# Embedding gathers of a recommendation model: slots filled with last rows ahead of bounded gathers

## The chip, the cores and the metric

The kernel runs on one core of a Trainium2 chip. The metric is the device time of one execution in microseconds (us), lower is better. A core has TensorE (matmuls), VectorE (DVE), ScalarE (ACT), GpSimd (POOL), and SyncE (SP), and 16 DMA engines. SP, ACT and GpSimd each have a DMA queue of their own.

## The reference

A DLRM-like model on a batch of 2048 samples: 26 categorical columns, each with a table of 12,500 rows of 128 floats, 13 dense features, a bottom network, all pairwise products of the 27 feature vectors, a top network.

```python
def reference(dense_x, cat_idx, emb_table, ...):
    fm = emb_table[jnp.arange(N_CAT)[None, :], cat_idx]          # 26 rows of 128 floats per sample
    h = jax.nn.relu(dense_x @ Wd1 + bd1)
    h = jax.nn.relu(h @ Wd2 + bd2)
    dense = jax.nn.relu(h @ Wdf + bdf)
    Z = jnp.concatenate([fm, dense[:, None, :]], axis=1)
    S = jnp.einsum('bie,bje->bij', Z, Z)
    iu, ju = np.triu_indices(N_CAT + 1, k=1)
    x = jnp.concatenate([S[:, iu, ju], dense], axis=-1)
    x = jax.nn.relu(x @ Wt1 + bt1)      # and so on for Wt2, Wt3, Wt4
    return jax.nn.sigmoid(x @ Wo + bo)
```

The indices come as int32. Columns 0, 2, 3, 18 and 24 are drawn from ranges that end at about 12,500; the other 21 columns are drawn from ranges that end at about 100,000. An index beyond the table reads the table's last row (12,499), so in those 21 columns about 7 of 8 samples read one and the same row.

## The kernel before

The batch is cut in 16 tiles of 128 samples, and four tiles make a chunk of 512. The networks work on a chunk, with features on the partitions; each layer's output block of 128 (or two) is a `strip`: its weights are loaded by SP into `raw`, split by ScalarE (L511) and VectorE (L447) into a high and a low part, and multiplied in three products (L618). `rest` are the strips of the layers t2, t3 and t4.

The tables lie as one array of 26 x 12,500 rows in HBM. For a tile, 26 indirect DMAs of GpSimd (L394) fetch 128 rows each, one per partition, into `gathered[:, k]`, k = tile number mod 2. VectorE has computed all row numbers at the start (L415 to L423: wrap negative ones, hold them between 0 and 12,499, add the table's first row). Before a tile's gathers GpSimd copies the tile's 26 columns of row numbers into `tile_rows` (L389), waits for its own copy, and then issues. The first two tiles are written out, the other 14 are in a loop of GpSimd; there a tile waits until `tile_flipped` says that the tile that used the slot before is no longer needed.

TensorE takes a tile in steps. `flip` 0 and 1 transpose the gathered rows (L648), and VectorE and ScalarE copy them to `feats` (L471, L552); after the second flip VectorE copies the dense features (L477) and raises `tile_flipped`. `pair` makes the products of the 27 vectors (L665), and ScalarE copies the odd half of them (L557). `regroup`, `stack` and strips of t1 follow per part.

The order of steps is written out in START (the bottom networks and the first chunk in two halves), BODY (a loop of three: `rest` of a chunk, mixed with the flips and pairs of the four tiles of the next at strips 0, 4, 8 and 11) and END (`rest` of the last chunk). In BODY, flip 0 stands before one strip, flip 1 before the next and pair before the third. Tiles 0 to 3 are flipped in START, 4 to 15 in BODY. All engines walk the same list of steps.

ScalarE first issues the DMAs of four constants (L501: biases, the identity for the transposes, the output weights), and both it and TensorE wait for all four before anything else.

## Time and profile before

| | |
|---|---|
| median of 3 runs | 705.46 us (701.57 to 709.0) |
| the profiled execution | 706.33 us, of which its span is 704.1 |
| TensorE busy | 579.4 us, 82% of the span |
| VectorE, ScalarE busy | 257.3 us (37%), 303.1 us (43%) |
| GpSimd busy | 428.3 us, 61%; nothing after 571 us |
| moved by DMA | 67.51 MB, of which 27.29 by the gathers' queue |

The span is the time from the first to the last record of the execution; the device time is a little longer. An engine's busy time doesn't count DMA issues, except for GpSimd, where an indirect DMA is an instruction whose record shows how long the engine worked at it. "Issue" in a wait is time in which the engine waited for nothing that the profile shows.

### The profile page before, as it was taken

The page shows a single profiled execution, that of the slowest core. Times are in us where ns is not written, and L with a number is a line of the kernel's source. Part 1 is how long each engine was busy: PE and PEld are TensorE (multiplying, and loading weights), DVE is VectorE, ACT ScalarE, POOL GpSimd, SP SyncE. Part 2 cuts the span into 40 slices and gives each one's busy share as a digit, 9 for nine tenths or more (in the row PEclk, how much of TensorE's full clock was granted, in tenths as well). Part 3 has the DMA queues.
Part 4 walks back from the last instruction along what each step waited for, and adds up shares of the span by engine and source line. Part 5 has one row for each costly group of instructions (what it writes and reads, how often), then busy time and mean ns, then how long its engine had stood idle before and what let it go on. Part 6 is the DMA issues. An engine that isn't in the chain of part 4 may idle for free.

```text
span 704.1 us, 15846 instructions
## 1 busy us (share of the span) xinstructions
PE 579.4 (82%) x6582; PEld 470.5 (67%) x6582; DVE 257.3 (37%) x384; ACT 303.1 (43%) x484; POOL 428.3 (61%) x437
## 2 busy tenths in 40 slices
PE   0777875448989867779989898889998987899997
PEld 0464655337877756657768787667786876688885
DVE  6443423223524223234424242345342433433331
ACT  2555633323725233345625252457352434554333
POOL 6777777777777777777767777777677730000000
PEclk9995997867999989799999998999999999999999
DMA  5443434534755545454545454546454531133330
GB/s 113 87 104 55 88 67 79 131 52 54 169 111 122 112 93 82 84 130 89 132 105 122 95 124 94 108 91 150 105 110 107 122 73 58 57 92 90 91 89 0
DMA packets 81188, 67.51 MB, mean 96 GB/s; under 512 B 9743, under 2 KB 74363, under 8 KB 81071
## 3 DMA queue, kind: packets, MB, share of 16 engines
q0 software_dynamic: 13312, 27.29, 25.4%
q1 hardware_dynamic: 67378, 39.15, 19.0%
q8 instruction: 57, 0.93, 0.5%
q10 hardware_dynamic: 434, 0.08, 0.1%
q14 instruction: 7, 0.06, 0.0%
HBM read 66.47 MB, written 0.01 MB: 94 GB/s over the span
## 4 chain that ended last, share of the span: by engine, by line
PE 52%; POOL 29%; issue 15%; ACT 1%; DMA 1%; DVE 1%; POOLq 0%; ACTq 0%
PE acc L618 43%; POOL gathered L394 29%; PE unit L665 4%; PE bank L648 4%; PE acc L628 1%; PE acc L677 1%; DMA gathered<-table,tile_rows 0%; ACT h L534 0%; DMA cat<-idx 0%; POOL tile_rows L389 0%; DVE x L463 0%; ACT x L536 0%; ACT rows L552 0%; ACT y L544 0%; ACT strip L511 0%
## 5 line engine op out<-in xcount | busy, mean ns | idle before, releaser
L394 POOL DMA_INDIRECT gathered<-table,tile_rows x416 | 422.9, 1017 | 135.0 <-issue 121.6
L618 PE MATMUL acc<-h,strip 128*128 128x512 f32 x1368 | 339.6, 407 | 6.7 <-issue 3.5
L618 PEld LDWEIGHTS acc<-h,strip 128*128 128x128 f32 x1368 | 265.5, 197 | 66.7 <-issue 4.8
L447 DVE TENSOR_TENSOR strip<-raw,strip 128x1024 fp32r<-128x1024 f32 (+1 forms) x80 | 92.3, 1155 | 298.6 <-ACT strip L511 297.3
L511 ACT ACTIVATE strip<-raw 128x1024 fp32r<-128x1024 f32 (+1 forms) x80 | 79.9, 1000 | 227.2 <-PE acc L618 227.2
L463 DVE TENSOR_TENSOR h<-whole,h 128x512 fp32r<-128x512 f32 (+1 forms) x112 | 72.8, 654 | 65.0 <-ACT h L542 65.0
L618 PE MATMUL acc<-x,strip 128*128 128x512 f32 (+1 forms) x480 | 94.4, 357 | 1.6 <-ACT h L542 1.6
L648 PE MATMUL bank<-eye,gathered 128*128 128x128 f32 x416 | 58.0, 297 | 40.7 <-DMA gathered<-table,tile_rows 36.5
L618 PEld LDWEIGHTS acc<-x,strip 128*128 128x128 f32 x480 | 79.8, 196 | 14.8 <-ACT h L542 2.4
L541 ACT ACTIVATE whole<-acc,bias 128x512 f32<-128x512 f32 (+1 forms) x112 | 72.8, 650 | 34.4 <-PE acc L618 32.0
L665 PE MATMUL unit<-feats 128*27 128x26 f32 x4096 | 53.2, 194 | 38.8 <-issue 31.6
L648 PEld LDWEIGHTS bank<-eye,gathered 128*128 128x128 f32 x416 | 52.9, 154 | 46.5 <-DMA gathered<-table,tile_rows 31.6
L665 PEld LDWEIGHTS unit<-feats 128*27 128x27 f32 x4096 | 44.3, 105 | 51.3 <-issue 43.1
L542 ACT ACTIVATE h<-acc,bias 128x512 fp32r<-128x512 f32 (+1 forms) x112 | 73.3, 655 | 0.0
L552 ACT ACTIVATE feats<-bank 128x512 f32<-128x512 f32 (+1 forms) x56 | 56.4, 1095 | 37.2 <-PE bank L648 37.1
L471 DVE COPY feats<-bank 128x512 f32<-128x512 f32 (+1 forms) x56 | 55.2, 1053 | 33.5 <-PE bank L648 33.5
L557 ACT ACTIVATE prods<-unit 128x416 f32<-128x416 f32 x16 | 8.3, 518 | 64.2 <-PE unit L665 64.2
L596 PE MATMUL acc<-wide_x,wide_w 128*128 128x512 f32 x16 | 12.0, 772 | 23.0 <-DVE wide_x L438 15.6
L596 PEld LDWEIGHTS acc<-wide_x,wide_w 128*128 128x128 f32 x16 | 4.5, 294 | 29.5 <-issue 15.6
L648 PEld LDWEIGHTS bank<-eye,prods 128*128 128x128 f32 (+1 forms) x130 | 17.5, 184 | 5.9 <-DVE rows L471 2.6
L648 PE MATMUL bank<-eye,prods 128*128 128x128 f32 (+1 forms) x130 | 19.9, 317 | 1.5 <-issue 1.5
L471 DVE COPY rows<-bank 128x104 f32<-128x104 f32 (+25 forms) x65 | 9.8, 210 | 16.1 <-PE bank L648 16.1
(35 smaller groups left out, 103.2 us busy)
## 6 DMA issues: line engine op xcount, KB each, us to landing
raw<-w_t SPq DMA_DIRECT2D x116, 256.0 KB
gathered<-table,tile_rows POOLq DMA_INDIRECT x416
raw<-w_t SPq DMA_DIRECT2D x36, 128.0 KB
raw<-w_t SPq DMA_DIRECT2D x20, 95.0 KB
raw<-w_d SPq DMA_DIRECT2D x4, 256.0 KB
feats<-xT SPq DMA_DIRECT2D x4, 104.0 KB
raw<-w_df SPq DMA_DIRECT2D x4, 64.0 KB
cat<-idx SPq DMA_DIRECT2D x1, 208.0 KB, 2.7
```

The costliest lines, as they stand in the source:

```text
L394: nc.gpsimd.indirect_dma_start(gathered[:, k, c, :], None, table, bass.IndirectOffsetOnAxis(tile_rows[:, k, c:c + 1], 0)).then_inc(gather_ ...
L447: nc.vector.tensor_tensor(strip[:, slot, 1, 0:blocks, :], raw[:, slot, 0:blocks, :], strip[:, slot, 0, 0:blocks, :].bitcast(F32), ALU.subtract
L463: nc.vector.tensor_tensor(parts[1], read, parts[0].bitcast(F32), ALU.subtract).then_inc(low_y, 1)
L471: last_read = nc.vector.tensor_copy(to, source)
L511: nc.scalar.activation(strip[:, slot, 0, 0:blocks, :], raw[:, slot, 0:blocks, :], ACT.Copy).then_inc(high_w, 1)
L541: nc.scalar.activation(whole[0:height, slot, 0:width], source, func, bias=b)
L542: nc.scalar.activation(parts[0], source, func, bias=b).then_inc(acc_read, 1)
L552: last_read = nc.scalar.activation(to, source, ACT.Copy)
L596: nc.tensor.matmul(acc[:, slot, :], wide_w[:, m * P:(m + 1) * P], wide_x[:, columns(step, p)], start=True, stop=True).then_inc(acc_done, 1)
L618: last_mm = nc.tensor.matmul(acc[:, slot, 0:width], strip[0:height, w_slot, a, k * together + m % together, :], region[0:height, b, place( ...
L648: last_t = nc.tensor.transpose(bank[0:height, number % BANKS, q * P:(q + 1) * P], source, eye[:])
L665: last_mm = nc.tensor.matmul(unit[J * s:J * s + FEATS, number % 2, v * CATS:(v + 1) * CATS], one, one[:, 0:CATS], start=True, stop=True)
```

## The change

Each slot `gathered[:, k]` is filled with the last row of each of the 26 tables before a tile's gathers: a plain DMA on ScalarE's queue reads the 26 rows for each of the 128 partitions (128 x 26 x 128 floats, 1.70 MB). The first two fills are issued ahead of the constants, the others at the pair step, after `tile_flipped`, of the tile that used the slot: 18 in all. VectorE computes row numbers in which an index held at 12,499 is raised by 2^22, beyond the array, with two more operations at the start. The gathers are given a bound and leave out rows beyond it. GpSimd's loop is gone: 416 gathers are written out, read `row_of` directly without `tile_rows`, and a tile waits for its fill (`filled`) in place of `tile_flipped`. At the end SP waits for the last fills too.

```diff
--- before.py
+++ after.py
@@ -20,6 +20,7 @@
 PARTS = [(0, HALF), (HALF, HALF)] + [(c * CHUNK, CHUNK) for c in range(1, CHUNKS)]
 TILES = B // P
 S = 4
+BEYOND = 1 << 22
 GROUPS = P // S
 UNIT = 16
 UNITS = GROUPS // UNIT
@@ -240,7 +241,6 @@
         cat = sb("cat", [P, TILES, CATS], I32)
         first_row = sb("first_row", [P, TILES, CATS], I32)
         row_of = sb("row_of", [P, TILES, CATS], U32)
-        tile_rows = sb("tile_rows", [P, 2, CATS], U32)
         y = sb("y", [1, B])
 
         bank = ctx.enter_context(nc.psum_tensor("bank", [P, BANKS, 512], F32))
@@ -253,13 +253,12 @@
         cat_in = sem("cat_in")
         raw_in = [sem("raw_in0"), sem("raw_in1")]
         gather_in = [sem("gather_in0"), sem("gather_in1")]
+        filled = [sem("filled0"), sem("filled1")]
         y_out = sem("y_out")
 
         zeroed = sem("zeroed")
         first_row_set = sem("first_row_set")
         cat_step = sem("cat_step")
-        rows_set = sem("rows_set")
-        rows_seen = sem("rows_seen")
         unit_zeroed = sem("unit_zeroed")
         wide_h = sem("wide_h")
         wide_ready = sem("wide_ready")
@@ -285,6 +284,8 @@
         wide_x_raw, wide_w_raw = feats_flat[:, 0:B], feats_flat[:, B:B + 512]
         products = [unit[:, u, 0:UNIT * CATS].rearrange("p (g i) -> p g i", i=CATS) for u in range(2)]
         wrapped = prods[:, 0:TILES, :]
+        last_row = prods[:, TILES:2 * TILES, :]
+        last_rows = table.rearrange("(c v) e -> c v e", v=VOCAB)[:, VOCAB - 1, :].partition_broadcast(P)
         block = ctx.enter_context(nc.Block())
 
         def columns(step, p):
@@ -379,31 +380,23 @@
             sp.wait_ge(acc_read, 2 + AFTER_BODY["acc"] + total(END)["acc"])
             sp.dma_start(out.rearrange("b o -> o b"), y[:]).then_inc(y_out, 16)
             sp.wait_ge(y_out, 16)
+            for k in range(2):
+                sp.wait_ge(filled[k], 16 * (TILES // 2 + 1))
 
         @block.gpsimd
         def _(pool):
             nc.gpsimd.iota(first_row[:], pattern=[[0, TILES], [VOCAB, CATS]], base=0,
                            channel_multiplier=0).then_inc(first_row_set, 1)
-            def gather(t, k, copies):
-
-                nc.gpsimd.tensor_copy(tile_rows[:, k, :], row_of[:, t, :]).then_inc(rows_set, 1)
-                pool.wait_ge(rows_set, copies)
-
-                pool.sem_inc(rows_seen, 1)
+            for t in range(TILES):
+                k = t % 2
+                if t < 2:
+                    pool.wait_ge(cat_step, 6 * (t + 1))
+                pool.wait_ge(filled[k], 16 * (t // 2 + 1))
                 for c in range(CATS):
                     nc.gpsimd.indirect_dma_start(
                         gathered[:, k, c, :], None, table,
-                        bass.IndirectOffsetOnAxis(tile_rows[:, k, c:c + 1], 0)).then_inc(gather_in[k], 16)
-
-            for k in range(2):
-
-                pool.wait_ge(cat_step, 4 * (k + 1))
-                gather(k, k, k + 1)
-            with pool.Fori(1, TILES // 2) as i:
-                for k in range(2):
-
-                    pool.wait_ge(tile_flipped, i * 2 + k - 1)
-                    gather(i * 2 + k, k, i * 2 + k + 1)
+                        bass.IndirectOffsetOnAxis(row_of[:, t, c:c + 1], 0),
+                        bounds_check=CATS * VOCAB - 1, oob_is_err=False).then_inc(gather_in[k], 16)
 
         @block.vector
         def _(dve):
@@ -415,12 +408,16 @@
             for n, tiles in enumerate((slice(0, 1), slice(1, TILES))):
                 given, kept = cat[:, tiles], wrapped[:, tiles]
                 nc.vector.tensor_scalar(kept, given, 0.0, float(VOCAB), ALU.is_lt, ALU.mult).then_inc(cat_step, 1)
-                dve.wait_ge(cat_step, 4 * n + 1)
+                dve.wait_ge(cat_step, 6 * n + 1)
                 nc.vector.tensor_tensor(kept, given, kept, ALU.add).then_inc(cat_step, 1)
-                dve.wait_ge(cat_step, 4 * n + 2)
+                dve.wait_ge(cat_step, 6 * n + 2)
                 nc.vector.tensor_scalar(kept, kept, 0.0, float(VOCAB - 1), ALU.max, ALU.min).then_inc(cat_step, 1)
-                dve.wait_ge(cat_step, 4 * n + 3)
-                nc.vector.tensor_tensor(row_of[:, tiles], kept, first_row[:, tiles], ALU.add).then_inc(cat_step, 1)
+                dve.wait_ge(cat_step, 6 * n + 3)
+                last = last_row[:, tiles]
+                nc.vector.tensor_scalar(last, kept, float(VOCAB - 1), float(BEYOND), ALU.is_ge, ALU.mult).then_inc(cat_step, 1)
+                nc.vector.tensor_tensor(kept, kept, first_row[:, tiles], ALU.add).then_inc(cat_step, 1)
+                dve.wait_ge(cat_step, 6 * n + 5)
+                nc.vector.tensor_tensor(row_of[:, tiles], kept, last, ALU.add).then_inc(cat_step, 1)
             for k in range(2):
                 nc.vector.memset(raw[:, k], 0.0).then_inc(low_w, 1)
             dve.sem_inc(low_y, 1)
@@ -497,6 +494,8 @@
         @block.scalar
         def _(act):
             act.sem_inc(acc_read, 2)
+            for k in range(2):
+                act.dma_start(gathered[:, k], last_rows).then_inc(filled[k], 16)
             for to, given in ((bias, biases), (eye, ident), (wo_s, wo), (bo_s, bo)):
                 act.dma_start(to[:], given).then_inc(constants_in, 16)
             act.wait_ge(constants_in, 16 * 4)
@@ -552,6 +551,9 @@
                                     last_read = nc.scalar.activation(to, source, ACT.Copy)
                                 last_read.then_inc(odd_bank_read, 1)
                     if kind == "pair":
+                        number = p.base["tile"] + p.local["tile"]
+                        act.wait_ge(tile_flipped, p.at("tile"))
+                        act.dma_start(gathered[:, (number - 1) % 2], last_rows).then_inc(filled[(number - 1) % 2], 16)
                         for u in range(1, UNITS, 2):
                             act.wait_ge(unit_done, p.at("unit", u + 1))
                             nc.scalar.activation(unit_target(step[2], u), products[1], ACT.Copy
```

On GpSimd, whose program stands here in its order, the two tiles ahead of the loop and the loop's body were these before (L389 is the copy, L394 the gathers):

```order
L389 COPY tile_rows<-row_of 128x26 [waits cat_step]
L394 DMA gathered<-table,tile_rows 128x128 [waits rows_set]
L394 DMA gathered<-table,tile_rows 128x128 x25
...
L389 ISA [waits tile_flipped]
L389 COPY tile_rows<-row_of 128x26
L390 REGISTER_ALU
L394 DMA gathered<-table,tile_rows 128x128 [waits rows_set]
L394 DMA gathered<-table,tile_rows 128x128 x25
```

and are these now, for the first four tiles (L396 is the gathers' line in the changed kernel):

```order
L396 DMA gathered<-table,row_of 128x128 [waits filled0,cat_step]
L396 DMA gathered<-table,row_of 128x128 x25
L396 DMA gathered<-table,row_of 128x128 [waits filled1,cat_step]
L396 DMA gathered<-table,row_of 128x128 x25
L396 DMA gathered<-table,row_of 128x128 [waits filled0]
L396 DMA gathered<-table,row_of 128x128 x25
L396 DMA gathered<-table,row_of 128x128 [waits filled1]
L396 DMA gathered<-table,row_of 128x128 x25
```

The copies and the loop are gone, and a tile's first gather waits for a fill.

On ScalarE at the start of its program, now:

```order
L498 DMA gathered<-table 128x26x128 x2
L500 DMA bias<-biases 128x29
L500 DMA eye<-ident 128x128
L500 DMA wo_s<-wo 128x2
L500 DMA bo_s<-bo 1x1
L510 ACT_TABLE_LOAD [waits raw_in0]
L510 ACTIVATE strip<-raw 128x1024 [waits constants_in]
```

The two fills stand ahead of the four constants, which came first before; the rest is as it was.

On ScalarE in the loop, at the pair step of the first tile (`whole` and `h` are the results of the strip ahead, `prods` the products that TensorE makes in this step), now:

```order
L540 ACTIVATE whole<-acc,bias 128x512 [waits low_y]
L541 ACTIVATE h<-acc,bias 128x512
L555 ISA
L556 DMA gathered<-table 128x26x128 [waits tile_flipped]
L558 ISA
L559 ACTIVATE prods<-unit 128x416 [waits unit_done]
```

Before, the copy of the products followed the strip's results directly; now the fill's issue, with its wait for `tile_flipped`, stands between.

## Rows read from the trace of the kernel before

**Rows 1.** The page's part 4, the chain of waits by engine

```profile
PE 52%; POOL 29%; issue 15%; ACT 1%; DMA 1%; DVE 1%; POOLq 0%; ACTq 0%
```

**Rows 2.** TensorE's waits: line, releaser, us in total, times, longest

```profile
PE bank L648 <- DMA gathered<-table,tile_rows: 36.5, 5, 14.7
```

**Rows 3.** Timeline of TensorE: start, length, engine, line, operation, idle before

```profile
112.47 3.67 PE L648 MATMUL bank<-eye,gathered 128*128 128x128 f32 x16 [8.46 <-DMA gathered<-table,tile_rows]
147.94 4.84 PE L648 MATMUL bank<-eye,gathered 128*128 128x128 f32 x26 [14.72 <-DMA gathered<-table,tile_rows]
285.86 3.67 PE L648 MATMUL bank<-eye,gathered 128*128 128x128 f32 x16 [6.48 <-DMA gathered<-table,tile_rows]
```

**Rows 4.** Timeline of GpSimd: first gather, a change of tile, the eighth tile's end

```profile
5.54 1.13 POOL L394 DMA_INDIRECT gathered<-table,tile_rows  x1 [0.94 <-POOL tile_rows L389]
...
109.73 0.21 POOL L389 COPY tile_rows<-row_of 128x26 uint32 x1
110.75 0.97 POOL L394 DMA_INDIRECT gathered<-table,tile_rows  x1 [0.81 <-POOL tile_rows L389]
...
282.46 0.94 POOL L394 DMA_INDIRECT gathered<-table,tile_rows  x1 [0.30 <-issue]
...
284.43 0.97 POOL L394 DMA_INDIRECT gathered<-table,tile_rows  x1 [0.81 <-POOL tile_rows L389]
```

**Rows 5.** Groups by line: count, busy us, mean ns, idle before and releasers

```profile
L394 POOL DMA_INDIRECT gathered<-table,tile_rows x416 | 422.9, 1017 | 135.0 <-issue 121.6 <-POOL tile_rows L389 13.1 <-DVE feats L477 0.3
```

**Rows 6.** Timeline: ends of flips (VectorE L477), and flips of tiles 11, 15

```profile
87.81 0.29 DVE L477 COPY feats<-dense 128x128 f32<-128x128 f32 x1
...
354.19 0.30 DVE L477 COPY feats<-dense 128x128 f32 x1
...
434.12 1.91 PE L648 MATMUL bank<-eye,gathered 128*128 128x128 f32 x16
...
499.31 0.31 DVE L477 COPY feats<-dense 128x128 f32 x1
...
575.56 1.91 PE L648 MATMUL bank<-eye,gathered 128*128 128x128 f32 x16
```

**Rows 7.** DMA queues: packets, MB, share of 16 engines; one load's KB, landing

```profile
q0 software_dynamic: 13312, 27.29, 25.4%
q1 hardware_dynamic: 67378, 39.15, 19.0%
...
cat<-idx SPq DMA_DIRECT2D x1, 208.0 KB, 2.7
```

**Rows 8.** The gathers' queue in 431.9 to 433.15 and in 400.25 to 401.5 us

```profile
q0 software_dynamic: 32, 0.07, 18.9%
...
q0 software_dynamic: 34, 0.07, 49.6%
```

**Rows 9.** Timeline: ScalarE's and TensorE's first work

```profile
13.21 1.28 ACT L511 ACT_TABLE_LOAD   x1 [13.21 <-DMA raw<-w_d]
...
15.58 1.19 PE L596 MATMUL acc<-wide_x,wide_w 128*128 128x512 f32 x2 [15.58 <-DVE wide_x L438]
```

**Rows 10.** Issues of weight loads by SP: ns min/median/max, first and last start

```profile
L364 SPq DMA_DIRECT2D raw<-w_t x112: 367/422/1562, 175.4 to 684.4; - x112
```

**Rows 11.** Timeline of ScalarE around the pair step of tile 8

```profile
357.90 0.68 ACT L542 ACTIVATE h<-acc,bias 128x512 fp32r<-128x512 f32 x1
...
362.47 0.52 ACT L557 ACTIVATE prods<-unit 128x416 f32<-128x416 f32 x1 [3.89 <-PE unit L665]
...
369.61 1.06 ACT L511 ACTIVATE strip<-raw 128x1024 fp32r<-128x1024 f32 x1 [6.62 <-PE acc L618]
```

**Rows 12.** Stretches: us, busy us (instructions) of PE, PEld, DVE, ACT, POOL, PEclk, DMA, GB/s

```profile
112.50:124.00 11.50, 9.98 (x207) 9.55 (x207) 6.32 (x9) 6.04 (x8) 8.98 (x9) 0.78 0.31 50
148.00:162.00 14.00, 9.35 (x288) 8.44 (x289) 3.95 (x6) 4.32 (x5) 10.65 (x12) 0.74 0.38 52
...
302.00:700.00 398.00, 364.86 (x3738) 296.31 (x3739) 146.12 (x210) 178.69 (x276) 202.30 (x201) 0.97 0.43 97
```

## Prediction

> **What bounds the kernel now.** I read the chain of waits first. 29% of it is GpSimd at the gathers, the rest mostly TensorE [rows 1], and in order of time the GpSimd part comes first: up to 285.9 us the chain is GpSimd issuing one gather after another, after that it is TensorE. The table of waits gives the price: TensorE stood idle 36.5 us in 5 waits for gathered rows [rows 2], the last of them ending at 285.86 us [rows 3]. GpSimd's own rows show why: a gather takes 0.94 us and 0.30 us pass before the next [rows 4]. Over all 416 the mean is 1.017 us, the excess being lengthened ones, and the idle time from issue is 0.29 us each [rows 5]. A tile is 26 gathers, so it takes 26 x (1.017 + 0.30) = 34.2 us, called T below. Between two tiles 1.02 us pass, from the end of a gather at 109.73, where the copy of the indices starts, to the next at 110.75 [rows 4]; 0.30 would do, so the copy and the wait for it cost 0.72 us a tile. Eight tiles take from 5.54 to 284.43 us, 34.9 us each, which is T plus that. The gather is bound by its issue, not by its transfer: the engines of the DMA spend only 25.4% on it [rows 7].
>
> After 286 us TensorE sets the pace, but not by much. In the loop a gather may start only when the slot's last tile was flipped; that happens at 354.5 us for tile 8, and tile 11 is wanted at 434.12; the next iteration has 499.6 and 575.56 [rows 6]. The two gathers between these points have 79.6 and 75.9 us.
>
> **What the change does, in terms.**
>
> *Gathers.* Of 26 columns, 21 are drawn from up to about 100,000 and held at 12,499, so 7/8 of their rows are left out: 21/26 x 7/8 = 71% of all rows. The trace has no gather with a bound on its index, so its duration must be bounded. From below: an instruction of GpSimd that writes next to nothing, the copy of 128x26, takes 0.22 us [rows 4], so 0.945 could fall to about 0.22 where nearly all is skipped. From above: the test is added for each of 128 indices and the skipped ones still cost what they did; with nothing saved it is 0.945 plus the test, for which the nearest row is again that copy, a walk over the indices, at up to 0.22 for 26 a partition. I take between: half of 0.945 goes with the rows written, so a mean gather is 0.945 x (1 - 0.5 x 0.71) = 0.61 us, with 0.07 of lengthening and 0.30 to the next 0.98, and T = 25.6 us. It is a choice between 0.22 and 1.17, on the ground that 128 rows written one by one are the only thing in this instruction that can take 0.9 us when the copy takes 0.22.
>
> The Trainium skill speaks against it: "DMA: Bandwidth & Descriptors", in its anatomy of a GpSimd DMA, calls descriptor generation small and variable, and says that many descriptors can be emitted before the incremental cost shows. By that rule T stays at 34.2 us; it is the first rival below.
>
> *Program written out.* No copy, no wait for it, no loop end: 0.72 us less per tile, T alone counts.
>
> *Fills.* A slot's fill is 128 x 26 rows of 512 bytes, 208 rows for each of 16 DMA engines. Bound from below by the weight loads: 19.0% of 16 x 704.1 us for 39.15 MB is 28 ns for 512 bytes [rows 7], so 5.8 us. From above by gathers of columns in which nearly all indices are the same row: a stretch of 1.25 us with 144 rows (18 of its 34 packets carry 8 rows each, the others are the semaphore's) has 49.6%, 69 ns a row, against 30 ns (18.9%, 128 rows) in a stretch with a column that is not held [rows 8]; that gives 14.4 us. All reads of a fill are of 26 rows only, which speaks for 69, but the engines can be at different rows, which speaks for 28. I take 40 ns: 8.3 us. The load of the indices lands 2.7 us after its start [rows 7], so a fill takes F = 11 us (8.5 to 17.1). It stands before the gathers of the slot, where nothing stood.
>
> *Where it is issued.* ScalarE issues the fill at the pair step. With a strip between, as in the whole loop, it is free for that at 358.6 us, 4.1 us after the flip [rows 6, 11]. So from flip to gather there are 15 us in the loop. Issuing itself takes ScalarE about the 0.42 us of a weight load's on SP [rows 10]; it waits 3.89 us there now and 6.62 after the next copy [rows 11], so that is covered, up to some 10 us. Queued behind it is the copy of the products, on which TensorE waits only two units later.
>
> *The start.* The two first fills stand in ScalarE's queue ahead of the constants, without which neither TensorE nor ScalarE's first split can begin. Now ScalarE begins at 13.21 and TensorE at 15.58 us [rows 9]. If a queue is served in order, the constants land after both fills: 0.8 + 2 x 8.3 + 2.7 = 20 us, 7 us later than 13.2 (2 to 19 at the bounds). TensorE's whole program moves by that. GpSimd begins at 0.8 + 11 = 11.8 us in place of 5.5.
>
> *Two more DVE operations* at 0.2 us each in the path to the first gather lie under the fill, and cost nothing.
>
> **The sum.** Without its waits TensorE would end at 704.1 - 36.5 = 667.6 us. Plus the later start, 7. Then the requirements on T, on the time line without waits: tile 7 is wanted at 285.86 - 36.5 = 249.3 (+7); GpSimd has it at 11.8 + 8 x 25.6 + 2 = 218.6, in time. (The 2 us are the landing: from the end of the last gather at 283.40 to TensorE's start at 285.86 it is 2.5 now [rows 3, 4], and fewer rows are in flight.) Tile 3 is the tight one: it is wanted at 147.94 - 23.2 = 124.7 (+7), and its slot is flipped at 88.1 (+7) [rows 3, 6], with no strip between flip and fill there, so 11 + 25.6 + 2 = 38.6 us stand against 36.6: a wait of 2 us. In the loop 15.1 + 2 x 25.6 + 2 = 68.3 is under 79.6 and 75.9. Span: 676.6. The granted clock is 0.74 to 0.78 after waits that end at 112.47 and 147.94, and 0.97 from 302 us on [rows 3, 12]: 11.5 x 0.19 + 14 x 0.23 = 5.4 us are lost there, of which I count 3 as regained. That makes 673.6, 30.5 less than this execution's span of 704.1. The device time of that execution is 706.33, the median shown 705.46, 0.9 less; so 675.
>
> **Rivals.**
>
> *The gather takes as long as before.* T = 34.2. Tile 7 comes at 11.8 + 273.6 + 2 = 287.4, against 249.3: the chain through GpSimd ends where it did, and the sum is 667.6 + 38.1 = 705.7; the 0.72 us saved eight times pay for the fill. But in the loop 15.1 + 68.4 + 2 = 85.5 us stand against 79.6 and 75.9: 5.9 and 9.6 us of waits on tiles 11 and 15. Span 721, time about 722 (715 with F 8.5, 740 with 17). For it: each gather lasts 0.94 to 0.95 us whatever its column. That row can't tell, as all of them write 128 rows. This is the case that ends on the other side, with one mechanism: the fill stands in the slot's path and nothing pays for it. Setting 11.8 + 8T + 2 - 249.3 + (17.1 + 2T - 79.6) + (17.1 + 2T - 75.9) to 36.5 gives T = 32.8. So the change is a loss unless a gather loses 0.054 us in the mean.
>
> *The bound test makes the gather longer*, and skipping saves nothing. Each 0.1 us a gather is 2.6 us a tile, 8 tiles and then 2 in each of two iterations, 12 x 2.6 = 31 us: 753 at 0.1.
>
> *A little is saved*, 0.03 to 0.08 us a gather: within 1% of before.
>
> *ScalarE is held while a fill's 3,328 descriptors are made.* At 14.4 us each it outlasts the 10 us of cover by 4, 16 times: over 60 us. Against it: the issues of the loop's weight loads, of up to 512 rows, last 0.37 to 0.42 us, with one outlier of 1.56 [rows 10]; but nothing as large as a fill is among them.
>
> **How the numbers follow.** The forecast (a gather shorter by over 0.08 us) gets 0.50: the only place for 0.9 us is work per row. Little saved 0.07. Same duration 0.20, since the skill's rule is for it. Longer 0.18. ScalarE held, or fills slower than all bounds, 0.05. Within 1% is about what a measurement can tell from no change. Faster is the first case: 0.50. Within 1%: little saved, plus a rest of the same duration with the fastest start, 0.09. Slower 0.41. The forecast's own range is 664 (start late by 2, clock regained 5) to 700 (F and start at their upper bounds with T = 25.6). The range over all reaches from 664 to 745: it takes in the second case up to 740 and a bit less than half of the third; what is left out is the rest of it, ScalarE held, and 0.02 below.
>
> **What will show it.** Right: the gather line's mean falls to about 0.7, with two lengths, long for 5 columns of 26 and short for 21; TensorE's waits for gathered rows are under 5 us; the chain has no GpSimd; TensorE starts at 20 to 25 us; the gather queue carries about 8 MB, and ScalarE's queue 30.7 MB in 18 fills. Wrong: one length near 0.95 or above; waits before tiles 3, 7, 11 and 15; GpSimd waiting for fills for over 20 us after a flip; issues on ScalarE's queue of several us.

## The result, and the profile after

| | before | after |
|---|---|---|
| median, same chip | 705.2 us (10 runs) | 749.9 us (10 runs) |
| ratio | | 1.0645, 95% interval 1.0606 to 1.0684 |
| span of the profiled execution | 704.1 us | 743.8 us |
| TensorE busy | 579.4 | 600.2 |
| GpSimd busy | 428.3 | 435.8 |
| moved by DMA | 67.51 MB | 79.12 MB |

The change made the kernel 6.4% slower, where 4% faster was forecast. The gathers' line of the changed kernel, min/median/max in ns and first and last start, and below it its group (count, busy us, mean ns, idle before), which answers to [rows 5]:

```profile
L396 POOL DMA_INDIRECT gathered<-table,row_of x416: 992/997/1969, 13.8 to 609.8; - x139
```

```profile
L396 POOL DMA_INDIRECT gathered<-table,row_of x416 | 435.1, 1046 | 174.3 <-issue 124.9
```

There is one length, 0.997 us, for columns in which 7 of 8 rows are left out and for those in which none is. It is longer than the 0.945 of before, not shorter. The DMA queues of the page (packets, MB, share of 16 engines), against [rows 7]:

```profile
q1 hardware_dynamic: 67378, 39.15, 18.1%
q10 hardware_dynamic: 60626, 30.75, 15.5%
q0 software_dynamic: 13312, 8.16, 4.8%
```

The gathers' queue moves 8.16 MB in place of 27.29, so the rows are left out; but it has exactly as many packets as before, 13,312, which is 32 a gather. TensorE's waits in the changed kernel (line, releaser, us in total, times, longest), against [rows 2]:

```profile
PE unit L667 <- issue: 52.0, 18, 4.7
PE bank L650 <- DMA gathered<-table,row_of: 25.4, 9, 12.4
PE acc L598 <- DMA bo_s<-bo: 24.1, 1, 24.1
PE acc L620 <- issue: 7.4, 4, 2.3
```

and of the same view of the kernel before, the line of the products (L665 there):

```profile
PE unit L665 <- issue: 31.6, 17, 2.5
```

GpSimd's waits:

```profile
POOL gathered L396 <- DMA gathered<-table: 49.4, 6, 18.2
```

Most of them stand ahead of tiles 0, 10 and 14 (12.5, 18.2 and 16.9 us). TensorE's last long wait for gathered rows is the one ahead of tile 7, which ends 10.8 us later than before, at 296.67 us in place of 285.86 [rows 3]:

```profile
296.67 3.68 PE L650 MATMUL bank<-eye,gathered 128*128 128x128 f32 x16 [5.78 <-DMA gathered<-table,row_of]
```

After 300 us only 0.8 of the 25.4 us are left. That does not mean that the fills and gathers stopped counting. The chain of waits, in order of time, still passes through the fill of tile 11, its gathers and its flip, and in the next iteration through those of tile 15 (start, length, what; the longest pieces):

```profile
405.87 11.28 DMA gathered<-table
452.26 2.37 DMA gathered<-table,row_of
454.67 1.97 PE bank L650 x16
...
563.14 11.00 DMA gathered<-table
609.79 2.27 DMA gathered<-table,row_of
612.10 1.96 PE bank L650 x16
```

In the loop the rows of tiles 11 and 15 land just when TensorE comes for them: two limits end together, GpSimd's chain and TensorE's own pace.

The 39.7 us of span come out of these lines: TensorE's waits for gathered rows fell by 11.1 (36.5 to 25.4); its start is 8.5 later (15.6 to 24.1); the idle time from issue rose by 20.4 ahead of the pair's products and by 3.9 ahead of the strips (3.5 to 7.4); and its work takes 20.8 us more. Together that is 42.5, a little over the 39.7, as smaller waits shrank. The same instructions take longer because of the clock: most of the matmuls of 512 columns take 0.39 us in both kernels, and more of them 0.6 to 0.85 us in the changed one (167 of 1616, before 89). The stretch from 302 to 700 us had a granted clock of 0.97 in [rows 12]; in the changed kernel it has 0.92 (the third figure from the end):

```profile
302.00:700.00 398.00, 351.37 (x3751) 284.17 (x3750) 137.65 (x200) 168.23 (x261) 211.83 (x203) 0.92 0.39 109
```

So two things happened. One is on GpSimd, where a gather is dearer and a fill stands ahead of each tile. The other is on TensorE and was in no part of the forecast: in the pair step it waits longer than before, for no tile and no semaphore, and its clock is lower.

### The profile page after: what moved, and what is told of

The parts are those of the page before. It is cut to its first block, busy times and chain, and to the rows that moved or that the text cites. A ratio compares the mean times of both kernels' runs of the same rounds, so it can differ in the third digit from the quotient of the medians.

```text
span 743.8 us, 16217 instructions
## 1 busy us (share of the span) xinstructions
PE 600.2 (81%) x6582; PEld 485.6 (65%) x6582; DVE 258.5 (35%) x388; ACT 302.8 (41%) x484; POOL 435.8 (59%) x421
## 2 busy tenths in 40 slices
DMA packets 141388, 79.12 MB, mean 106 GB/s; under 512 B 11885, under 2 KB 139867, under 8 KB 141263
## 3 DMA queue, kind: packets, MB, share of 16 engines
q10 hardware_dynamic: 60626, 30.75, 15.5%
q0 software_dynamic: 13312, 8.16, 4.8%
## 4 chain that ended last, share of the span: by engine, by line
PE 41%; POOL 32%; issue 19%; DMA 6%; POOLq 1%; ACT 1%; DVE 0%; ACTq 0%
PE acc L620 33%; POOL gathered L396 32%; DMA gathered<-table 5%; PE bank L650 4%; PE unit L667 2%; DMA gathered<-table,row_of 1%; PE acc L630 1%; POOLq L396 1%; PE acc L679 1%; DVE x L460 0%; ACT x L535 0%; ACT rows L551 0%; ACT h L533 0%; POOLq L216 0%; ACT y L543 0%
## 5 line engine op out<-in xcount | busy, mean ns | idle before, releaser
L396 POOL DMA_INDIRECT gathered<-table,row_of x416 | 435.1, 1046 | 174.3 <-issue 124.9
L620 PE MATMUL acc<-h,strip 128*128 128x512 f32 x1368 | 353.7, 420 | 9.4 <-issue 6.2
L620 PEld LDWEIGHTS acc<-h,strip 128*128 128x128 f32 x1368 | 275.2, 204 | 73.5 <-issue 8.1
L620 PE MATMUL acc<-x,strip 128*128 128x512 f32 (+1 forms) x480 | 97.5, 365 | 2.5 <-ACT h L541 1.3
L620 PEld LDWEIGHTS acc<-x,strip 128*128 128x128 f32 x480 | 82.5, 203 | 16.1 <-ACT h L541 1.9
L650 PE MATMUL bank<-eye,gathered 128*128 128x128 f32 x416 | 57.7, 296 | 29.0 <-DMA gathered<-table,row_of 25.4
L598 PE MATMUL acc<-wide_x,wide_w 128*128 128x512 f32 x16 | 12.0, 774 | 30.0 <-DMA bo_s<-bo 24.1
L598 PEld LDWEIGHTS acc<-wide_x,wide_w 128*128 128x128 f32 x16 | 4.5, 294 | 36.6 <-DMA bo_s<-bo 24.1
L650 PEld LDWEIGHTS bank<-eye,prods 128*128 128x128 f32 (+1 forms) x130 | 19.4, 188 | 6.4 <-issue 3.3
L650 PE MATMUL bank<-eye,prods 128*128 128x128 f32 (+1 forms) x130 | 22.1, 339 | 1.7 <-issue 1.7
## 6 DMA issues: line engine op xcount, KB each, us to landing
gathered<-table ACTq DMA_DIRECT2D x18, 1664.0 KB, 10.7
```

The lines of the kernel that those rows point to most:

```text
L396: nc.gpsimd.indirect_dma_start(gathered[:, k, c, :], None, table, bass.IndirectOffsetOnAxis(row_of[:, t, c:c + 1], 0), bounds_check=CATS * ...
L598: nc.tensor.matmul(acc[:, slot, :], wide_w[:, m * P:(m + 1) * P], wide_x[:, columns(step, p)], start=True, stop=True).then_inc(acc_done, 1)
L620: last_mm = nc.tensor.matmul(acc[:, slot, 0:width], strip[0:height, w_slot, a, k * together + m % together, :], region[0:height, b, place( ...
L650: last_t = nc.tensor.transpose(bank[0:height, number % BANKS, q * P:(q + 1) * P], source, eye[:])
```

## The experiments

The theory after the profile (A): a gather's time is a fixed cost plus the bound test, rows left out give nothing; the fills add waits and, by their traffic, hold up TensorE in its pair step. The rivals differ by experiment. Times are medians with the ratio to the kernel before on the same chip (its medians were 704.4 to 705.7).

### The bound alone

```diff
                         gathered[:, k, c, :], None, table,
-                        bass.IndirectOffsetOnAxis(tile_rows[:, k, c:c + 1], 0)).then_inc(gather_in[k], 16)
+                        bass.IndirectOffsetOnAxis(tile_rows[:, k, c:c + 1], 0),
+                        bounds_check=CATS * VOCAB - 1, oob_is_err=False).then_inc(gather_in[k], 16)
```

> The kernel before, with the bound added to its 416 gathers and nothing else; no index lies beyond it, so all rows are fetched. Theory A (the bound test costs 0.05 us in every gather, whatever it skips): the gather's median goes from 0.945 to 0.997 us, a tile grows by 1.35 us, the chain through GpSimd up to tile 7 by 8 x 1.35 = 11 us, and tiles 11 and 15, which have little slack in the loop, add a few; 715 to 722 us in all. Rival B (the longer gather comes from rows left out, which need a detour, not from the test): median stays at 0.945 us and the time within 1% of 705.

722.3 us, ratio 1.024 (1.019 to 1.029). The gathers' line:

```profile
L394 POOL DMA_INDIRECT gathered<-table,tile_rows x416: 992/997/2050, 5.6 to 585.7; - x139
```

The test costs 0.052 us in each gather, with no row left out, and 17 us in the kernel. Rival B falls: the rows left out play no part in the longer gather.

### GpSimd's program written out, alone

```diff
-            with pool.Fori(1, TILES // 2) as i:
-                for k in range(2):
-                    pool.wait_ge(tile_flipped, i * 2 + k - 1)
-                    gather(i * 2 + k, k, i * 2 + k + 1)
+            for t in range(TILES):
+                k = t % 2
+                if t < 2:
+                    pool.wait_ge(cat_step, 4 * (t + 1))
+                else:
+                    pool.wait_ge(tile_flipped, t - 1)
+                for c in range(CATS):
+                    nc.gpsimd.indirect_dma_start(
+                        gathered[:, k, c, :], None, table,
+                        bass.IndirectOffsetOnAxis(row_of[:, t, c:c + 1], 0)).then_inc(gather_in[k], 16)
```

> The kernel before with GpSimd's program written out, row numbers read from row_of, no copy of them; no bound, no fills. Between tiles 0.3 us pass in place of 1.02, 0.72 us less a tile. Theory A (GpSimd's chain sets the time up to tile 7): 8 x 0.72 = 6 us less, of which half may come from the first copy's wait; 698 to 701 us. Rival B (416 written-out gathers bring instruction loads that stall GpSimd or take DMA time from others): 705 or more.

698.1 us, ratio 0.991 (0.987 to 0.994): 7 us less, the 8 x 0.72 of the forecast and one more for the first gather, which now starts at 4.5 us. Rival B falls. This is the one part of the change that pays, and this kernel beats both, the kernel before by under 1%.

### Half the rows in each gather

From the third tile on, on the written-out kernel:

```diff
+                n = P if t < 2 else P // 2
...
-                        gathered[:, k, c, :], None, table,
-                        bass.IndirectOffsetOnAxis(row_of[:, t, c:c + 1], 0)).then_inc(gather_in[k], 16)
+                        gathered[0:n, k, c, :], None, table,
+                        bass.IndirectOffsetOnAxis(row_of[0:n, t, c:c + 1], 0)).then_inc(gather_in[k], 16)
```

> The kernel with GpSimd's program written out, no bound and no fills; from the third tile on each gather fetches the rows of 64 partitions in place of 128. The other half keeps what the first tiles had, so the output is not the reference's. Theory A (a gather's 0.945 us is mostly a fixed cost, and that is why leaving out rows gave nothing): the duration stays above 0.8 us. Rival B (it is work per index, done for skipped rows as well): it falls to 0.5 to 0.65 us; TensorE then sets the pace and the time is 667 to 680 us.

The gathers of 64 rows take 0.903 us, those of 128 took 0.944 in the written-out kernel:

```profile
L392 POOL DMA_INDIRECT gathered<-table,row_of x416: 893/903/2067, 4.5 to 544.5; - x139
```

```profile
L391 POOL DMA_INDIRECT gathered<-table,row_of x416: 940/944/2071, 4.5 to 558.2; - x139
```

So 64 rows fewer save 0.041 us, 0.6 ns a row, and some 0.86 us are fixed (0.944 less twice 0.041). Even a way to leave out indices that saved all of a row's cost could take off no more than 0.08 us. Rival B falls. The time is 683.7 us (two runs), ratio 0.968 (0.964 to 0.973), 14.4 us under the written-out kernel. The forecast's formula counts 12 tiles (the eight up to tile 7 and two in each of two iterations); the first two gather whole tiles here, so 10 are left, 10 x 26 x 0.041 = 11 us by the medians. So the formula comes near, as it should where TensorE waits for GpSimd's chain.

### The fills, with every row fetched

The bound is taken from the changed kernel; the fills stay, and nothing needs them:

```diff
-                        bass.IndirectOffsetOnAxis(row_of[:, t, c:c + 1], 0),
-                        bounds_check=CATS * VOCAB - 1, oob_is_err=False).then_inc(gather_in[k], 16)
+                        bass.IndirectOffsetOnAxis(row_of[:, t, c:c + 1], 0)).then_inc(gather_in[k], 16)
...
-                nc.vector.tensor_tensor(row_of[:, tiles], kept, last, ALU.add).then_inc(cat_step, 1)
+                nc.vector.tensor_copy(row_of[:, tiles], kept).then_inc(cat_step, 1)
```

> The changed kernel without the bound: row numbers are not raised, every row is fetched, and the fills stay although nothing needs them. Theory A (test of the bound costs 0.05 us a gather): median 0.945 us, and by the 12 tiles that stand in the chain 12 x 26 x 0.052 = 16 us less than the changed kernel, about 733 us; the fills cost the rest against the written-out kernel, over 30 us. Rival B (rows that are left out relieve the DMA engines much, 27 MB become 8): then fetching them all beside the fills costs at least as much as the test gives back, 745 us or more.

746.7 us, ratio 1.061 (1.056 to 1.067): 3 us less than the changed kernel, not 16. Theory A missed here, and the waits of TensorE say why:

```profile
PE unit L666 <- issue: 71.2, 17, 6.3
...
PE acc L619 <- issue: 12.1, 4, 3.7
PE bank L649 <- DMA gathered<-table,row_of: 11.5, 2, 10.7
```

The waits for rows fell from 25.4 to 11.5, as they should with shorter gathers, and all but 0.8 of them are one wait that ends at 150 us. But the idle time from issue rose from 52.0 + 7.4 to 71.2 + 12.1. So behind 150 us TensorE goes nearly all by its own pace: with fills and whole gathers in flight this other limit is nearly as late as GpSimd's chain.

### The constants first

```diff
-            for k in range(2):
-                act.dma_start(gathered[:, k], last_rows).then_inc(filled[k], 16)
             for to, given in ((bias, biases), (eye, ident), (wo_s, wo), (bo_s, bo)):
                 act.dma_start(to[:], given).then_inc(constants_in, 16)
+            for k in range(2):
+                act.dma_start(gathered[:, k], last_rows).then_inc(filled[k], 16)
```

> The changed kernel with the four constants issued ahead of the two first fills on ScalarE's queue. TensorE then starts at about 16 to 20 us in place of 24.1. Theory A (the chain at the start is GpSimd's, behind the first fill): TensorE's earlier start is used up by longer waits for gathered rows, and the time stays within 1% of 750, as GpSimd's start moves by under 3 us. Rival B (the later start of TensorE is paid in full): 742 us.

754.2 us, ratio 1.070 (1.066 to 1.074), about 4 us more than the changed kernel. This run does not decide between the two, as its condition was not met. TensorE started only 2.7 us earlier, since `wide_x` was late (21.4 us) beside the fills, and the move of GpSimd's start was underrated, from 13.81 to 18.66 us in place of under 3. The time moved as GpSimd's start did, by 4 to 5 us, which fits theory A; what TensorE's late start costs by itself stays open. TensorE's first wait:

```profile
PE acc L598 <- DVE wide_x L435: 21.4, 1, 21.4
```

### Fills of one column

In the changed kernel all fills but the first two are cut from 1.70 to 0.06 MB:

```diff
-                        act.dma_start(gathered[:, (number - 1) % 2], last_rows).then_inc(filled[(number - 1) % 2], 16)
+                        act.dma_start(gathered[:, (number - 1) % 2, 0:1], last_rows[:, 0:1]).then_inc(filled[(number - 1) % 2], 16)
```

> The changed kernel with the fills in the loop and at all pair steps cut to one of 26 columns, 0.06 MB; the two first fills are whole. Rows left out keep what an earlier tile had, so the output is not the reference's. Order, waits and gathers are as in the changed kernel. Theory A (traffic of the fills holds up TensorE's instructions and GpSimd's start): issue time ahead of the products is back at about 31 us, GpSimd's waits for fills fall under 15 us, and what is left is the bound test (17 us, as measured alone), minus the written-out program (7), plus the late start (up to 8.6, mostly hidden behind GpSimd's): 715 to 722 us. Rival B (the order and the wait through ScalarE cost, not the bytes): 740 or more.

720.0 us, ratio 1.022 (1.014 to 1.030). Rival B falls. Idle time from issue ahead of the products is 33.4 us; GpSimd's waits for fills are 19.6 (under 15 were expected), of which 11.6 are the first. So of the 45 us that the change costs, 30 are the bytes of the fills in the loop and at the pair steps of the start. The rest is the bound (17), less the written-out program (7), plus some 5 that are left over for the first fills and the order; no run measures these 5.

### The traffic alone

The written-out kernel, without bound and fills. In the loop each pair step issues a transfer of a fill's size and row length to a spare place in HBM. Only ScalarE waits for it, ahead of the next one, and SP at the end:

```diff
                     if kind == "pair":
+                        number = p.base["tile"] + p.local["tile"]
+                        if number > AFTER_START["tile"]:
+                            act.wait_ge(tile_flipped, p.at("tile"))
+                            act.wait_ge(idle_in, p.it * (16 * p.each["tile"]) + 16 * (number - AFTER_START["tile"]))
+                            act.dma_start(spare, last_rows).then_inc(idle_in, 16)
                         for u in range(1, UNITS, 2):
                             act.wait_ge(unit_done, p.at("unit", u + 1))
```

> The written-out kernel without bound and without fills of slots, but in the loop each pair step issues on ScalarE's queue a transfer of a fill's size and row length, from the same last rows to an unused place in HBM. Nothing on GpSimd or TensorE waits for it: only the traffic of the 12 fills in the loop is there. Theory A (the traffic holds up TensorE's instructions in the pair step): each of the 12 pair steps in the loop waits 1.5 to 3 us more for issue, 20 to 36 us in all, and the clock falls with it; 715 to 735 us. Rival B (only the waits for fills and the bound cost): within 1% of 698.

733.4 us, ratio 1.040 (1.035 to 1.045), 35 us more than without the traffic (698.1). Rival B falls. The added wait for `tile_flipped` on ScalarE is not what costs: the fills of one column have it in the same place, and their idle time from issue was 33.4 us, against 51.2 here.

### The same traffic behind the pair step

The five added lines of the diff above stand behind the loop over `u` in place of ahead of it, so that ScalarE issues the transfer after its copy of the products.

> As the run with the traffic of 12 fills alone (733 us), but the transfer is issued behind ScalarE's copy of the pair's products, 4 to 6 us later, so that the same bytes no longer run beside TensorE's pair step. Theory A (what costs is the pair step, in which TensorE goes through its instructions fastest and waits for their arrival): idle time from issue falls from 51 + 12 to about 30 us, and the time to 700 to 708 us. Rival B (any 20 MB more in the loop cost as much, wherever they stand): 725 to 735 us.

702.2 us, ratio 0.997 (0.993 to 1.000). The same 20.5 MB, some microseconds later, cost 4 us in place of 35, and these 4 are hardly clear of the noise. TensorE's lines, with the traffic beside the pair step and then behind it:

```profile
PE unit L662 <- issue: 51.2, 20, 6.4
...
PE acc L615 <- issue: 12.2, 3, 6.2
```

```profile
PE unit L662 <- issue: 32.4, 17, 2.8
```

and the stretch from 302 to 700 us of each, in the same order (the clock is the third figure from the end):

```profile
302.00:700.00 398.00, 346.87 (x3505) 281.45 (x3505) 138.27 (x199) 168.71 (x261) 192.07 (x190) 0.93 0.52 130
```

```profile
302.00:700.00 398.00, 364.95 (x3620) 295.89 (x3618) 145.58 (x208) 178.86 (x276) 193.74 (x188) 0.97 0.53 134
```

The idle time from issue is back to 32.4 (the written-out kernel has 31.9), and the clock from 0.93 to 0.97. What TensorE waits for shows in the pair step of tile 8. In the changed kernel 238 of the 256 products run, then it stands idle for 4.74 us (a stand, below), then the last 18 run:

```profile
377.82 0.43 PE L667 MATMUL unit<-feats 128*27 128x26 f32 x18 [4.74 <-issue]
```

Before, the same place had 2.30 us:

```profile
361.88 0.32 PE L665 MATMUL unit<-feats 128*27 128x26 f32 x18 [2.30 <-issue]
```

This step has 512 instructions (256 weight loads and 256 matmuls) in 5.9 us before and 7.4 after, where half a strip has 48 in 5.7. A DMA queue of kind "instruction" carries 57 packets of 16 KB in each kernel. One of them falls into this stand. From 373.1 to 375.2 us the fill's queue held 98.2% of the 16 engines and no instruction packet passed; in 375.2 to 376.4 one did, and TensorE went on at 377.82 (packets, MB, share of the engines):

```profile
q10 hardware_dynamic: 1206, 0.62, 98.2%
...
q8 instruction: 1, 0.02, 6.0%
```

Before, the packet of this place passed in 359.4 to 360.6 us, and TensorE went on at 361.88. It is so all through: each of the 17 stands of over 1 us in the changed kernel and each of the 17 before has one such packet, and TensorE goes on a nearly constant time after the packet's end, 1.3 us in the median in both (1.1 to 1.6 before, 0.6 to 1.6 after). What differs is when the packet starts: in the mean 0.5 us ahead of the stand before, 0.4 us into it in the changed kernel, and 1.6 us into it in the run with whole gathers beside the fills; with the traffic behind the pair step it is 0.5 us ahead again.

In the changed kernel every stand of over 2 us in a pair step is followed, within 2 us of its end, by a stretch at the lower of the two clock levels (1.2 GHz, a granted clock of 0.50); before, where the stands are shorter, three of those of over 2 us are not. This stretch lasts from 376.8 to 383.4 us behind the stand of 4.74 us, and before from 363.4 to 366.6 behind the one of 2.30:

```profile
376.80:383.40 6.60, 5.58 (x30) 4.44 (x30) 0.00 (x0) 0.52 (x1) 1.00 (x1) 0.50 0.58 163
```

```profile
363.40:366.60 3.20, 3.20 (x9) 2.42 (x9) 0.00 (x0) 0.00 (x0) 2.44 (x3) 0.50 0.43 55
```

So a long stand is paid twice, in idle time and in slower matmuls behind it: TensorE's busy time is 593.1 us with the traffic beside the pair step and 580.7 with it behind.

That bytes in this step cost TensorE time is shown by the two runs. That they do it by holding up its instructions is shown by the packets in the traces; no edit tried it by itself. The Trainium skill, "Runtime: NRT & Kernel Launch", on the mechanics of instruction fetch, says that an engine's program comes in blocks of 16 KiB, 256 instructions, through a DMA queue of its own, and that crossing a block's end is mostly hidden. The packets of 16 KB agree with its size of a block, by which this step takes two of them, an estimate. That the cost is mostly hidden doesn't hold here, where 17 waits take 31.6 us even before the change.

### The fill behind the pair's copy

In the changed kernel, the three lines of the fill (wait for `tile_flipped`, number, DMA) are moved from ahead of the loop over `u` to behind it.

> The changed kernel with the fill issued behind ScalarE's copy of the pair's products, not ahead of it, so that the fill's 1.7 MB no longer run beside TensorE's pair step. Theory A (in the pair step TensorE waits for its instructions, which come by DMA and are held up by the fill): the idle time from issue ahead of the pair's products goes from 52.0 us back towards 31.6; GpSimd gets each fill about 6 us later, so its waits for fills grow from 49 to some 80 us and TensorE's for gathered rows from 25 to 40; the sum is near 750, within 2%. Rival B (the issue time has another cause, such as the lower clock): it stays at 50 us and the time goes up to 765.

745.2 us, ratio 1.055 (1.051 to 1.060). The idle time from issue falls to 20.5 us, under that of before; why so far is not shown. The smaller gathers are not enough as a reason, since the fills of one column had them too, with 33.4 us. TensorE's waits for rows rise to 72.4, where 40 were expected, and GpSimd's for fills fall to 45.6, where 80 were; so the time was as expected and its parts were not. Rival B falls. The same change with a clean pair step is hardly better: what is saved on one side is waited for on the other.

```profile
PE bank L650 <- DMA gathered<-table,row_of: 72.4, 11, 13.7
...
PE unit L667 <- issue: 20.5, 16, 2.3
```

With the bound taken away as well:

> The changed kernel with the fills issued behind the pair's copy and without the bound; every row is fetched. With the fills ahead of the pair, taking the bound away gave 3 us, since TensorE waited for its instructions in place of rows. Theory A (two limits beside each other; with the pair step clear, GpSimd's chain is the only one left, and the bound counts in it in full): 12 x 26 x 0.052 = 16 us less than the 745 us with bound, 727 to 731 us. Rival B (full gathers beside the fills slow both again): 740 us or more.

735.7 us, ratio 1.045 (1.040 to 1.050): 9.5 us less than with the bound, between the two expectations. TensorE's waits for rows are 49.9 us, 22.5 fewer, but those from issue are 33.3, 13 more. This kernel has neither the bound nor traffic beside the pair, and it is 37.6 us slower than the written-out one. Against that kernel TensorE starts 9.5 us later (24.5 for 15.0), waits 18.4 us more for rows (49.9 for 31.5) and works 10.3 us longer at a lower clock. So the price is that of the fills ahead of the slots and of the late start; GpSimd waited 54.6 us for fills in it.

## Why the prediction was wrong, step by step

- **What bounds the kernel** held. GpSimd's chain up to tile 7, 34.2 us a tile, and the narrow room in the loop stood: without fills, the formula gave 11 us for gathers shorter by 0.041 in 10 tiles (14 measured), and 16 for 12 tiles of gathers longer by 0.052 (17 measured). Beside fills it failed: the same 16 us were 3 with the fill ahead of the pair and 9.5 behind it, since there TensorE's own pace is a second limit.
- **The gathers: this step failed.** "Half of 0.945 goes with the rows written" was a choice between 0.22 and 1.17 us. Measured, the rows left out save nothing, the test adds 0.052, and a row's own cost is 0.6 ns of 0.945 us. The ground given, that only work on 128 rows could fill 0.9 us, was wrong: a fixed cost fills it. (Two slips of the working change nothing: 26 x 0.98 is 25.5 and not 25.6, and the copy in [rows 4] takes 0.21 us.) The rule of the Trainium skill that stood against it, in "DMA: Bandwidth & Descriptors", anatomy of one DMA on the GpSimd path, is that many descriptors can be emitted before the incremental cost shows. The trace of the 64-row run agrees: 64 rows more cost 0.041 us.
- **The program written out**: 0.72 us a tile, 6 us; measured 7.
- **The fills' length** came out right, 11 us from issue to landing forecast and 10.7 in the page, but by two errors that offset each other. The rows of a fill took 31 ns (15.5% of 16 x 743.8 us over 60,032 rows) and not 40, near the lower bound of 28, though all engines read the same 26 rows. That is 6.4 us for 208 rows in place of 8.3; the other 4.3 us were forecast as 2.7.

```profile
gathered<-table ACTq DMA_DIRECT2D x18, 1664.0 KB, 10.7
```

- **From flip to gather in the loop**: 15 us forecast. At tile 8, whose slot tile 10 takes, the flip ended at 369.1, ScalarE issued at 371.1, 2 us later and not 4.1, and the gather started at 382.2, 13 us after the flip and 18.2 after GpSimd was ready:

```profile
371.07 0.38 ACTq L556 DMA_DIRECT2D gathered<-table  x1
...
382.19 1.00 POOL L396 DMA_INDIRECT gathered<-table,row_of  x1 [18.20 <-DMA gathered<-table]
```

- **The start**: TensorE 7 us later forecast, 8.5 measured. GpSimd's first gather was forecast at 11.8 us and started at 13.8.
- **The clock** was counted as 3 us regained; it fell from 0.93 to 0.90 in the mean of the profiled executions, and TensorE's work took 20.8 us more.
- **The rivals.** The first had the gather's duration unchanged, 722 us; the second had it longer, 31 us for each 0.1 over that, so 738 at 0.052. The second was the case for the gather, and its sum comes near. By its terms at 0.052 (T = 35.55), tile 7 is 12.4 us later than before and the loop 20.9 us longer, 33.3 in all. From flip to flip, tile 7 was 10.8 us later, the stretch from there to the flip of tile 15 (612.10 in place of 575.56) 25.7 longer, and what follows 3.2: the 39.7 us of span. So 6.4 us of span were in no case (the rest of the way to the median of 749.9 is that the profiled execution took 745.67). No run divides them; what no case had is the fills' traffic in TensorE's pair step, which alone cost 35 us. The two limits run beside each other, so that their prices can't be added. ScalarE held for long fell in the loop, where each fill's issue took 0.37 to 0.40 us, but at the start it was held for 17 us. The forecast looked at ScalarE and the weight loads as what a fill could disturb, and took TensorE's 31.6 us of idle time from issue as given. That row was the one to ask about.

## What to carry to other kernels

Before a change thins out the work of an instruction, find how its time depends on that work: here a gather of 64 rows took 0.90 us and one of 128 rows 0.945, so that leaving out rows could not pay. A large background transfer is not free because no engine waits for it: beside a step of many short matmuls 20 MB cost 35 us, some microseconds later 4. Where a profile shows idle time from issue on the busiest engine, keep bulk transfers away from it, and look whether instruction packets fall into its stands. And a wait that has gone from the table is not a limit that has gone: in the loop the rows landed just as TensorE came for them, and clearing one limit only showed the other.

## What was unexpected of the hardware

- A gather that leaves out rows still sends as many packets: 13,312 with 27.29 MB, 13,312 with 8.16 MB. So do gathers of 64 rows (13,312 with 15.36 MB), so the count says nothing of what was fetched.
- The third DMA issued on ScalarE's queue behind two fills was held for 11.26 us, the two fills' own issues took 5.55 together, while each later fill was issued in 0.37 to 0.40:

```profile
0.81 5.55 ACTq L498 DMA_DIRECT2D gathered<-table  x2
...
6.38 11.26 ACTq L500 DMA_DIRECT2D bias<-biases  x1
```

- Reading one row from all engines at once is not slow for a plain transfer (31 ns for 512 bytes), while gathers of such rows took 69 ns a row in the one stretch of 1.25 us in [rows 8].
